# A four-layer graph network: node phases written out with four gather buffers, and layer 2's basis on both partition halves between the SiLUs

## What was changed

The four node phases that follow a layer get a new function. Its groups are written out instead of looped; gathered rows have four buffers, loads, tables and h have two; GpSimd's indirect DMAs read their indices from the resident arrays, without a copy; the table's copy out of PSUM is ScalarE's (VectorE's before layer 2). In the last phase GELU runs one group ahead, the scaling by the deviation is ScalarE's (seven activations), and `ln_bias` is added to x in the phase before. Layer 1's `b_lin` is folded into the row of `b_edge`. In layer 2 the distances are loaded two chunks ahead, columns 0 to 2047 of a chunk on partitions 0 to 50 and the other 1536 on partitions 64 to 114; Square runs before the fourth SiLU of the chunk before, Exp before its last. The first node phase keeps the old function.

```diff
-            node_phase(nc, k, a, None, 0)
+            first_node_phase(nc, k, a, None, 0)

+            ch.link(v.tensor_tensor(k.we[64:65, :], k.we[64:65, :], k.b1[64:65, :], ALU.add))

+def node_phase(nc, k, a, post, pre):
+    AHEAD = 4
+            rg = [ph.sb(f"rg{r}", [P, GT, W]) for r in range(AHEAD)]
...
+            def gather(g):
+                if g >= AHEAD:
+                    pool.wait_ge(rows_used, g - AHEAD + 1)
+                for t in range(GT):
+                    n = g * GT + t
+                    pool.indirect_dma_start(rg[g % AHEAD][:, t, :], None, rows,
+                                            bass.IndirectOffsetOnAxis(ap=k.end_row[:, n:n + 1], axis=0)).then_inc(rows_in[g % AHEAD], 16)
+
+            def scatter(g):
+                to, at = (k.starts, 132) if pre == 3 else (k.spread, 0)
+                pool.wait_ge(tab_ready, g + 1)
+                for t in range(GT):
+                    n = g * GT + t
+                    pool.indirect_dma_start(to, bass.IndirectOffsetOnAxis(ap=k.start_row[:, n:n + 1], axis=0),
+                                            tab[g % 2][:, t, at:TW], None).then_inc(sent[g % 2], 16)
+
+            if GATHER:
+                for g in range(AHEAD):
+                    gather(g)
+            for g in range(NG):
+                if SPREAD:
+                    scatter(g)
+                if GATHER and g + AHEAD < NG:
+                    gather(g + AHEAD)
...
+                def result(g):
+                    xg, s = k.X[:, group(g), :], scaled[g % 2]
+                    v.wait_ge(scale_done, g + 1)
+                    ch.link(v.tensor_tensor(s[:, :, :], s[:, :, :], bc_mid(k.lns[:, :], GT), ALU.mult))
+                    v.tensor_tensor(xg, s[:, :, :], xg, ALU.add).then_inc(x_done, 1)
+
+                gated(0)
+                for g in range(NG):
+                    if g + 1 < NG:
+                        gated(g + 1)
+                    v.wait_ge(gelu_done, g + 1)
+                    if g >= 1:
+                        v.wait_ge(scale_done, g)
+                    center(y[g % 2][:, :, :])
+                    if g >= 1:
+                        result(g - 1)
+                    deviate(g)
+                result(NG - 1)
...
+            def table(g):
+                q = g % 2
+                act.wait_ge(tab_ps, g + 1)
+                if g >= 2:
+                    act.wait_ge(tab_out[q], g // 2 * 16 * stores)
+                    act.wait_ge(sent[q], g // 2 * 16 * GT)
+                pc = psC[g % NPC][:, 0:GT * ST].rearrange("p (t c) -> p t c", c=ST)[:, :, 0:NC]
+                act.activation(tab[q][:, :, 0:NC], pc, ACT.Copy).then_inc(tab_ready, 1)
...
+                gelu(0)
+                for g in range(NG):
+                    if g + 1 < NG:
+                        gelu(g + 1)
+                    square(g)
+                    act.wait_ge(r_ready, g + 1)
+                    for t in range(GT):
+                        last = act.activation(scaled[g % 2][:, t, :], cen[:, t, :], ACT.Copy, scale=r7[:, t:t + 1])
+                    last.then_inc(scale_done, 1)
...
 # layer 2's edge phase
-            dist = ph.sb("dist", [51, JC * P])
-            rbf = ph.sb("rbf", [51, JC * P])
+            rbf = [ph.sb(f"rbf{z}", [115, 2048]) for z in range(2)]
...
-            def load_dist(c):
-                sp.dma_start(dist[:, :], a["dist_T"][0:1, bass.ds(c * (JC * P), JC * P)].to_broadcast([51, JC * P])).then_inc(dist_in, 16)
+            def load_dist(q, c):
+                z, lo = q % 2, c * (JC * P)
+                sp.dma_start(rbf[z][0:51, :], a["dist_T"][0:1, bass.ds(lo, 2048)].to_broadcast([51, 2048])).then_inc(dist_in[z], 16)
+                sp.dma_start(rbf[z][64:115, 0:1536], a["dist_T"][0:1, bass.ds(lo + 2048, 1536)].to_broadcast([51, 1536])).then_inc(dist_in[z], 16)
...
-                    if layer == 2 and not (final and q == BUFS - 1):
-                        sp.wait_ge(dist_used, i * BUFS + q + 1)
+                    if layer == 2 and not (final and q >= BUFS - 2):
+                        sp.wait_ge(z_ready, i * TB + (q + 2) * NB)
                         sp.sem_inc(waited, 1)
-                        load_dist(i * BUFS + (q + 1))
+                        load_dist(q, i * BUFS + (q + 2))
...
-                        act.wait_ge(dist_in, n * 16 + 16)
-                        act.wait_ge(z_ready, n * NB + NB)
-                        act.activation(rbf[:, :], dist[:, :], ACT.Square, bias=k.rbf_bias[0:51, 0:1], scale=k.rbf_scale[0:51, 0:1]).then_inc(dist_used, 1)
-                        act.wait_ge(dist_used, n + 1)
-                        act.activation(rbf[:, :], rbf[:, :], ACT.Exp, scale=-50.0).then_inc(rbf_ready, 1)
-                        act.wait_ge(w_ready, n * NB + NB)
                         for b in range(NB):
+                            if b == 3 and more:
+                                distance(*ahead)
+                            if b == NB - 1 and more:
+                                basis(*ahead)
+                            act.wait_ge(w_ready, n * NB + b + 1)
                             act.wait_ge(z_ready, n * NB + b + 1 + NB)
                             act.activation(u[:, b * 512:(b + 1) * 512], ring(zps, q * NB + b), ACT.Silu).then_inc(u_ready, 1)
...
-                            pe.matmul(ring(zps, q * NB + b), k.fw1[:, :], rbf[:, b * 512:(b + 1) * 512], start=True, stop=True).then_inc(z_ready, 1)
+                            lo, at = (0, b * 512) if b < 4 else (64, (b - 4) * 512)
+                            pe.matmul(ring(zps, q * NB + b), k.fw1[lo:lo + 51, :], rbf[q % 2][lo:lo + 51, at:at + 512], start=True, stop=True).then_inc(z_ready, 1)
```

More of the change, by code:

```diff
@@ L169, in setup_phase @@
             (k.fw1[0:50, :], a["L2_gnn_fw1"]), (k.fw1[50:51, :], a["L2_gnn_fb1"]),
+            (k.fw1[64:114, :], a["L2_gnn_fw1"]), (k.fw1[114:115, :], a["L2_gnn_fb1"]),
             (k.fw2[:, :], a["L2_gnn_fw2"]),
@@ L240, in _ @@
             v.tensor_scalar(dist[:, :], dist[:, :], 10.0, 0.5, ALU.is_le, ALU.mult).then_inc(cut_arg, 1)
-            ch.link(v.tensor_scalar(k.rbf_bias[0:51, :], part[0:51, :], -10.0 / 49.0, None, ALU.mult))
-            ch.link(v.tensor_scalar(k.rbf_scale[0:51, :], part[0:51, :], 49.5, None, ALU.is_lt))
-            ch.link(v.tensor_tensor(k.rbf_bias[0:51, :], k.rbf_bias[0:51, :], k.rbf_scale[0:51, :], ALU.mult))
+            ch.step(v.memset(k.rbf_bias[:, :], 0.0))
+            ch.link(v.memset(k.rbf_scale[:, :], 0.0))
+            for lo in (0, 64):
+                at = slice(lo, lo + 51)
+                ch.step(v.tensor_scalar(k.rbf_bias[at, :], part[at, :], -float(lo), -10.0 / 49.0, ALU.add, ALU.mult))
+                ch.link(v.tensor_scalar(k.rbf_scale[at, :], part[at, :], lo + 49.5, None, ALU.is_lt))
+                ch.link(v.tensor_tensor(k.rbf_bias[at, :], k.rbf_bias[at, :], k.rbf_scale[at, :], ALU.mult))
+            ch.link(v.tensor_tensor(k.we[64:65, :], k.we[64:65, :], k.b1[64:65, :], ALU.add))
             ch.link(v.tensor_copy(dst_f[:, :], dst_i[:, :]))
@@ L491, in two_ahead, with first_node_phase @@
         behind(g)
-def node_phase(nc, k, a, post, pre):
+def first_node_phase(nc, k, a, post, pre):
     NT, NG = k.NT, k.NG
@@ L942, in edge_phase @@
             wps = ph.ps("wps", [P, 2048])
-            dist_in, dist_used = ph.sem("dist_in"), ph.sem("dist_used")
-            rbf_ready = ph.sem("rbf_ready")
+            dist_in = [ph.sem(f"dist_in{z}") for z in range(2)]
+            rbf_clear, squared, rbf_ready = ph.sem("rbf_clear"), ph.sem("squared"), ph.sem("rbf_ready")
             z_ready, u_ready, w_ready, w_used = (ph.sem(x, credit=NB) for x in ("z_ready", "u_ready", "w_ready", "w_used"))
@@ L980, in _ @@
             if layer == 2:
-                load_dist(0)
+                sp.wait_ge(rbf_clear, 2)
+                load_dist(0, 0)
+                load_dist(1, 1)
             if layer == 0:
@@ L1038, in _ @@
                 ch.link(v.memset(last[:, 132:136], -BIG))
+            if layer == 2:
+                for z in range(2):
+                    v.memset(rbf[z][:, :], 0.0).then_inc(rbf_clear, 1)
             def fill(i, q, c):
@@ L1142, in _, with distance, basis, turn @@
         def _(act):
-            with act.Fori(0, TURNS) as i:
+            def distance(i, q):
+                z, n = q % 2, i * BUFS + q
+                act.wait_ge(dist_in[z], i * (BUFS // 2 * 32) + (q // 2 + 1) * 32)
+                act.activation(rbf[z][:, :], rbf[z][:, :], ACT.Square, bias=k.rbf_bias[:, 0:1], scale=k.rbf_scale[:, 0:1]).then_inc(squared, 1)
+            def basis(i, q):
+                z, n = q % 2, i * BUFS + q
+                act.wait_ge(squared, n + 1)
+                act.activation(rbf[z][:, :], rbf[z][:, :], ACT.Exp, scale=-50.0).then_inc(rbf_ready, 1)
+            def turn(i, final):
                 for q in range(BUFS):
@@ L1158, in _ @@
                     if layer == 2:
-                        act.wait_ge(dist_in, n * 16 + 16)
```

(21 more changed lines are left out.)

281 lines of the change are left out of this document (added).

## What the kernel has to compute

```python
h = relu(layernorm(x)); x = x + L0(h)   # attention over 4 heads, softmax per destination
h = relu(layernorm(x)); x = x + L1(h)   # aggr[src] += h[dst] @ W_lin + b_lin + edge_attr @ W_edge + b_edge
h = relu(layernorm(x)); x = x + L2(h)   # below
h = relu(layernorm(x)); x = x + L3(h)   # attention; out = layernorm(gelu(agg)) * ln_scale + ln_bias

# L2: radial basis of the distance of an edge
rbf = exp(-(distances[:, None] - centers) ** 2 / (2 * width * width))      # 50 centers
W = (silu(rbf @ fw1 + fb1) @ fw2 + fb2) * cut[:, None]
messages = (h[src] @ pw + pb) * W
agg = segment_sum(messages, dst)
return h + (silu(agg @ mw1 + mb1) @ mw2 + mb2)
```

## Baseline

| what | us |
|---|---|
| median of 3 runs | 11045.51 (11043.73 to 11049.23) |
| the profiled execution, its own time | 11035.24 |
| its span in the trace | 11033.5 |
| node phase between layers 0 and 1, first index copy to last scatter | 2766.7 to 3072.2 |
| node phase between layers 1 and 2, first sum on VectorE to last table | 6136.6 to 6370.7 |
| layer 2's edge phase, first gather to the seam's gather | 6377.3 to 8424.4 |
| node phase between layers 2 and 3, first index copy to last scatter | 8431.4 to 8768.3 |
| layer 3's seam and the last node phase, to the end of the span | 10807.7 to 11033.5 |

### Profiler output for the unedited kernel

The page is one execution under the profiler, slowest core; times in us unless marked ns, Lnnn a source line. Parts: engine busy times, 40 slices in busy tenths (PEclk is TensorE's granted clock), DMA queues, the critical chain, the costliest instruction groups (busy, mean ns, idle before and its releaser), DMA issues. The chain is left out here.

```text
span 11033.5 us, 101362 instructions
## 1 busy us (share of the span) xinstructions
PE 5522.5 (50%) x25095; PEld 4439.9 (40%) x25095; DVE 6130.6 (56%) x14809; ACT 2333.6 (21%) x4091; POOL 7790.1 (71%) x7075
## 2 busy tenths in 40 slices
PE   3015665565266555555552267876886433333330
PEld 2015655565254444444442134443443333333330
DVE  7827777777565444444442645455554345555556
ACT  2001111111243333333331033333332200000002
POOL 0567777776668888888888167777774577777774
PEclk7557777777555555555555556555555655555555
DMA  7835555554355555555554533434432244444442
GB/s 256 302 116 192 188 189 191 187 192 147 87 114 87 95 87 86 86 86 87 94 87 45 185 114 120 126 120 128 126 121 72 49 111 118 117 118 115 113 117 67
DMA packets 599284, 1388.89 MB, mean 126 GB/s; under 512 B 172180, under 2 KB 427414, under 8 KB 548358
## 3 DMA queue, kind: packets, MB, share of 16 engines
q0 software_dynamic: 401696, 474.45, 24.0%
q1 hardware_dynamic: 189198, 805.66, 20.8%
q10 hardware_dynamic: 8064, 105.98, 2.4%
HBM read 750.29 MB, written 635.28 MB: 126 GB/s over the span
## 5 line engine op out<-in xcount | busy, mean ns | idle before, releaser
L1028 POOL DMA_INDIRECT e_row<-tab,e_sidx x3136 | 2987.8, 953 | 1233.4 <-issue 954.9
L1342 POOL DMA_INDIRECT by_src<-e_sums,e_to x1568 | 2502.7, 1596 | 531.5 <-issue 389.6
L1028 POOL DMA_INDIRECT e_row<-tab0s,e_sidx x1568 | 1508.2, 962 | 478.9 <-issue 477.5
L1127 DVE SCALAR_TENSOR_TENSOR e_row<-e_row,e_kb 128x132 f32<-128x132 f32 (+1 forms) x4536 | 1621.0, 357 | 162.3
L1473 PE MATMUL e_sps<-e_f,e_same 128*128 128x128 f32 x3136 | 766.4, 426 | 1142.7 <-issue 1096.8
L1189 PE MATMUL e_eT<-ident,e_row 128*128 128x128 f32 x3136 | 712.2, 313 | 1229.1 <-DMA e_row<-tab0s,e_sidx 1229.1
L1215 PE MATMUL e_scp<-wet,e_eft 16*128 16x4 f32 x3136 | 677.5, 349 | 1297.2 <-DMA e_eft<-in_edge_attr_T 1297.2
L1215 PEld LDWEIGHTS e_scp<-wet,e_eft 16*128 16x128 f32 x3136 | 672.8, 327 | 1302.1 <-issue 676.8
L1473 PEld LDWEIGHTS e_sps<-e_f,e_same 128*128 128x128 f32 x3136 | 703.4, 329 | 1184.5 <-issue 1123.6
L880 DVE SCALAR_TENSOR_TENSOR e_f<-e_f,e_kb 128x132 f32<-128x132 f32 x3024 | 1080.5, 357 | 108.7
L1189 PEld LDWEIGHTS e_eT<-ident,e_row 128*128 128x128 f32 x3136 | 551.2, 220 | 1233.1 <-issue 1233.1
(11 more groups left out here) (280 smaller groups left out, 7515.6 us busy)
## 6 DMA issues: line engine op xcount, KB each, us to landing
rows<-e_row SPq DMA_DIRECT2D x112, 1904.0 KB, 6.9
e_f<-spread SPq DMA_DIRECT2D x112, 1848.0 KB, 7.7
spread<-zero_rows ACTq DMA_DIRECT2D x56, 1848.0 KB
rows<-e_row SPq DMA_DIRECT2D x56, 1792.0 KB
e_attr<-in_edge_attr_T SPq DMA_DIRECT2D x56, 896.0 KB, 11.3
e_row<-tab,e_sidx POOLq DMA_INDIRECT x3136
by_src<-e_zero SPq DMA_DIRECT2D x98, 480.0 KB
n_part<-by_src SPq DMA_DIRECT2D x98, 448.0 KB, 5.9
```

Of the source, the lines that this page charges most:

```text
L1028: pool.indirect_dma_start(R[q][:, j, 0:GC], None, table, bass.IndirectOffsetOnAxis(ap=sidx[q][:, j:j + 1], axis=0)).then_inc(rows_in[q], 16)
L1127: ch.link(v.scalar_tensor_tensor(out=rq[:, j, 0:SUM], in0=prev, scalar=kb[q][:, j:j + 1], in1=rq[:, j, 0:SUM], op0=ALU.mult, op1=ALU.add))
L1342: pool.indirect_dma_start(k.by_src[j % SUMS], bass.IndirectOffsetOnAxis(ap=to[q][:, j:j + 1], axis=0), sums[q][:, j, :], None, compute_op= ...
```

## Expected

The prediction took GpSimd's gathers to bind layer 2's edge phase, with gains from its tail and the node phases. The terms summed to -183 us, discounted to -175 us, giving 10870 us, range 10815 to 10940.

## Timing with the edit

The edit saved 1.7% of the run time.

The changed kernel takes 10846.76 us (median of 4 runs, 10844.77 to 10848.42), with the kernel before at 11044.62 us beside it: a ratio of 0.9825, 95% interval 0.9811 to 0.9839. The medians lie 198 us apart; by the ratio it is 193 us. The profiled execution spans 10846.5 us, 187.0 less than the 11033.5 before. The phases stand apart by barriers, so the trace says where the 187 us came from. GpSimd's instructions mark them: a node phase runs here from the start of the seam's last scatter to the first GpSimd DMA of the next phase.

A forecast was written before the change was run, and what follows sets the result against it.

The forecast's parts named there:

- Layer 2's gathers stay, the tail shrinks by 43 us: Layer 2's edge phase: gathers stay 56 x 35 us; the 76 us after the last gather become 30 to 35, -43 us.
- Layers 0 to 1: Node phase between layers 0 and 1: 98 gathers and 98 scatters at about 1.30 us, 255 us instead of 306, -48 us.
- Layers 2 to 3: Node phase between layers 2 and 3: 337 us to some 290, TensorE and ScalarE's serial way taking about 16 us a group, -45 us.
- Last phase: Last node phase: two VectorE passes of 1.09 us leave, GELU and one wait overlap; a group 13.9 to 10.3 us, -42 us.
- Layer 1 to 2: Node phase between layers 1 and 2: VectorE's own work remains, -5 us.
- The discount of 8 us: Whole kernel: the summed -183 us was cut to -175 us, as the loops may bind elsewhere.
- The other side: Layer 2: basis and table loads delay the sixth SiLU, 40 us a chunk, 280 us added against 140 saved, 11185 us; slower: 0.03.

## Afterwards

### Why the prediction was right, and which of its sizes and reasons were not

The main cause: in each place that gained, GpSimd issues indirect DMAs of about 1.25 us, and the change takes away most of what made it stand still between or behind them. The places are these.

- At the end of layer 2 it stood for 76 us behind its last gather, for engines that lagged because distances were loaded only one chunk ahead. With the distances loaded two chunks ahead and nothing else changed, 45 of these us were gone.
- Between layers 2 and 3 its scatters waited 53.8 us for the table, afterwards 5.5 us.
- In the last phase it waited 45.3 us for its one row buffer, afterwards not at all.
- Between layers 0 and 1 it stood mostly at its own index copies: 9.5 us of copies and 22.6 us of gaps behind them, of the 51.6 us that went. What makes up most of these gaps is argued below, not isolated.

Run-ahead has to come with it: the changed kernel with two row buffers instead of four (one in the last phase) took 11299.63 us, more than the 11049.05 of the kernel before. Writing out the loops of the kernel before and nothing else gave 11034.02 beside 11037.17 us, no difference. The kernel before with four row buffers and nothing else was not tried, so between layers 2 and 3 the shares of the row buffers, the second table buffer and ScalarE's copy of the table are not separated.

The prediction said 10870 us, range 10815 to 10940; measured 10846.76. Point by point:

- **Layer 2's gathers stay, the tail shrinks by 43 us.** The size is right: 1970.3 and 1976.3 us of gathers, the tail 76.9 to 31.7, -45.2 us. But the forecast put the tail down to several things at once (basis between the SiLUs, half the columns, loads two ahead), and the last is enough. With distances loaded two chunks ahead in the kernel before, and the basis left where it was, the tail was 31.4 us and the kernel took 10996.12 beside 11049.05. With all of the layer 2 part it was 31.1 us and 10995.11. TensorE had waited 455 us for a basis for which ScalarE had waited 485 us on the distances' DMA.
- **Layers 0 to 1: 306 to 255 us, -48** (its own numbers are 51 apart). Mis-sized: -33.1 us. The step that missed is the 255 us, 196 instructions at 1.30 us with issue: in the trace after it is 1.39 us each, 273 us. The DMAs take 113.7 + 99.9 us, 12.7 us more than before, as GpSimd, now without pauses, more often runs into a pass of VectorE. GpSimd's lines of this phase, before:

```profile
L625 POOL DMA_INDIRECT spread<-n_tab,n_sidx x98 | 103.6, 1057 | 42.0 <-issue 22.6 <-POOL n_sidx L620 10.7 <-DVE n_tab L754 5.7
L608 POOL DMA_INDIRECT n_rg<-rows,n_gidx x98 | 97.3, 993 | 39.4 <-issue 27.5 <-POOL n_gidx L604 11.9
L604 POOL COPY n_gidx<-end_row 128x7 int32 (+1 forms) x14 | 6.7, 476 | 13.1 <-DVE n_y L658 10.5 <-SPq L108 2.5
L620 POOL COPY n_sidx<-start_row 128x7 int32 (+1 forms) x14 | 2.8, 197 | 3.3 <-DMA spread<-n_tab,n_sidx 3.3
```

  and after:

```profile
L984 POOL DMA_INDIRECT n_rg<-rows,end_row x98 | 113.7, 1160 | 32.7 <-issue 29.6 <-POOLq L91 3.1
L992 POOL DMA_INDIRECT spread<-n_tab,start_row x98 | 99.9, 1019 | 29.9 <-issue 29.9
```

  Gone are 22.6 us of gaps behind index copies, 9.5 us of copies, and 19.5 us of waits for VectorE and for the scatters' DMAs; 12.7 us of longer DMAs and 9.4 us more of issue stand against them. With the copies put back into the changed kernel the phase grew by 5.6 us only, as a DMA started there 0.28 us behind its copy, not 0.85 us. The old function has one semaphore increment of GpSimd more between the two. If that costs the 0.57 us, it makes 16 us for 28 copies, half of this phase's gain; it was not isolated.
- **Layers 2 to 3: 337 to 290 us, -45.** Mis-sized: -69.3 us. The step that missed was that the serial way through TensorE and ScalarE would bind at some 290 us. First gather to last scatter took 267.6 us, and GpSimd waited for the table 5.5 us in all: the run-ahead lets the table of a group be ready when its scatter is due. GpSimd's own sum, 248 us in the forecast, binds; it too was short, at 263 us of DMAs and issue. The 85 us in which the forecast saw GpSimd wait around its scatters hold 25.0 us of issue, which its 248 us count already.
- **Last phase: -42 us by two VectorE passes less.** The size is right (-43.8), the reason is wrong, and that it came out is luck. With one row buffer instead of four, and VectorE still relieved of its passes, the phase took 213.6 us against 211.9 before. With four buffers and the scaling back on VectorE it took 165.9 us. In the kernel before, the 13.9 us of a group were a cycle: the buffer's release (the end of VectorE's L688), the index copy, 9.5 us of gathers, landing, the next release (timeline before):

```profile
10991.38 0.19 POOL L604 COPY n3None_gidx<-end_row 128x7 int32 x1 [3.54 <-DVE n3None_y L688]
10992.37 0.97 POOL L608 DMA_INDIRECT n3None_rg<-rows,n3None_gidx  x1 [0.81 <-POOL n3None_gidx L604]
...
11000.90 0.94 POOL L608 DMA_INDIRECT n3None_rg<-rows,n3None_gidx  x1 [0.30 <-issue]
```

  With four buffers the gathers follow each other without a wait, 7 at 1.40 us with issue, 9.8 of the 10.0 us of a group (line of the phase after):

```profile
L984 POOL DMA_INDIRECT n3None_rg<-rows,end_row x98 | 108.1, 1103 | 33.0 <-issue 29.6 <-PEq L87 3.5
```

  Whether the GELU one group ahead and the bias moved to an earlier phase matter was not tried.
- **Layer 1 to 2: -5 us.** Near: from VectorE's first sum to its last table the phase went from 234.2 to 227.1 us, -7.1; with layer 1's edges in front of it, -5.2.
- **The discount of 8 us** was on the wrong side: the missed terms, +15 and -24 us, came out 9 us faster together. That they nearly cancel is luck too.
- **The other side** (the basis holds back the sixth SiLU, 40 us a chunk) did not happen: a chunk takes 35.3 us, 35.2 before, and TensorE waited for the basis once, 30.1 us, at the start. TensorE has slack, since it waits 566 us for VectorE, which waits 748 us for rows.

### What to carry to other kernels

Where one engine issues at a fixed price and never idles, ask only what makes it idle: put its waits in a list, and give each buffer on that list one stage more. Depth and order belong together: code that works on group g + 1 before it ends group g needs the rows of g + 1 issued ahead of any wait for the result of g, or more buffers turn into a longer serial way (with two row buffers instead of four the changed kernel was 182.5 and 218.3 us slower in the phases between layers 0 and 1 and 2 and 3, and slower than the kernel before with one). A gain of the right size is no proof of its reason: variants of a few lines showed that the basis on both partition halves between the SiLUs adds nothing to the earlier loads, that the scaling moved to ScalarE adds nothing to the four buffers, and that written-out loops bring nothing alone.

### What the hardware showed that was not expected

A VectorE pass can hold up GpSimd's indirect DMAs. Between layers 2 and 3 of the kernel after, the timeline of both engines:

```profile
8382.29 0.95 POOL L984 DMA_INDIRECT n_rg<-rows,end_row  x1 [0.31 <-issue]
...
8385.27 1.09 DVE L1067 TENSOR_TENSOR X<-n_y,X 128x896 f32<-128x896 f32 x1
...
8385.36 1.82 POOL L984 DMA_INDIRECT n_rg<-rows,end_row  x1 [0.30 <-issue]
...
8386.40 1.09 DVE L1071 TENSOR_REDUCE n_s<-X 128x7 f32<-128x896 f32 x1
8387.49 0.95 POOL L984 DMA_INDIRECT n_rg<-rows,end_row  x1 [0.30 <-issue]
...
8387.73 1.09 DVE L1073 TENSOR_TENSOR n_cen<-X,n_m 128x896 f32<-128x896 f32 x1
```

The gather at 8385.36 begins 0.09 us after a pass with two inputs in SBUF and ends 0.82 us after the pass does, 1.82 us instead of 0.95. The one at 8387.49 began before the pass at 8387.73 and keeps its 0.95 us, as does the one at 8382.29, which began while VectorE ran none. In the three phases of the kernel after that gather rows, 122 DMAs of GpSimd began 0.05 us or more into such a pass, and none ended sooner than 0.82 us behind it, however early in the pass it had begun; 82 of them took over 1.15 us. The 13 that began within 0.04 us of the start of such a pass kept 0.94 to 0.96 us. So did, at 0.94 to 0.99 us, the 4 that began inside a pass with one input in PSUM and the 45 inside a reduction, which has one input. Between layers 0 and 1 of the kernel after, 35 of 196 gathers and scatters take over 1.15 us, 25 us beyond 0.95 each in sum; before the change it was 24 of 196 and 12.5 us, with GpSimd pausing more. In the kernel before with its loops written out, 37 of 196 were over 1.15 us, and the scatters took 115.5 us instead of 103.6. The Trainium skill says, on the page "SBUF — State Buffer" in "Who interferes with whom", that a VectorE instruction with two SBUF inputs contends with a GpSimd instruction that reads SBUF, and that the one which starts first keeps the port for its whole length; the rows agree, since these gathers read their indices from SBUF, but for the 13 that by the profile's times began up to 0.04 us behind a pass and were not held up.

Written-out code was no faster than the hardware loops (11034.02 against 11037.17 us). And in the old node phases a gather started 0.85 us behind its index copy, looped or written out, against 0.28 us in the changed kernel with the copies put back, where one semaphore increment less stands between them.
